# A decoder layer on one core: the router's products taken together near the end, and matmuls in idle time at the seam

**Trace summary.** How to read it: one execution, slowest core, us unless ns; L and a number is a source line. 1 busy time by engine, 2 the same in 40 slices (tenths; PEclk the granted TensorE clock), 3 DMA queues, 4 the chain that set the end, 5 groups by cost and what they waited for, 6 DMA issues and landing times.

```text
span 633.7 us, 10574 instructions
## 1 busy us (share of the span) xinstructions
PE 602.4 (95%) x3088; PEld 467.4 (74%) x3088; DVE 492.4 (78%) x1378; ACT 308.3 (49%) x521; POOL 226.5 (36%) x293
## 2 busy tenths in 40 slices
PE   9999899999999999999999998879999999999785
PEld 7787788888888888888888886647667676765452
DVE  5687777777777777777777878788989989998486
ACT  6755553544544444444445436434545455442326
POOL 1571111111110210210210203565877868765445
PEclk9999999999999999999999999889999999999988
DMA  8610001001001000001010005653344443422007
GB/s 360 215 50 2 18 17 34 17 18 34 17 17 33 17 17 34 15 18 24 9 33 17 17 18 166 172 144 105 103 134 117 120 127 102 113 74 55 9 1 266
DMA packets 23811, 45.23 MB, mean 71 GB/s; under 512 B 5248, under 2 KB 6144, under 8 KB 23776
## 3 DMA queue, kind: packets, MB, share of 16 engines
q1 hardware_dynamic: 23776, 44.82, 23.4%
HBM read 23.31 MB, written 4.19 MB: 43 GB/s over the span
## 4 chain that ended last, share of the span: by engine, by line
PE 67%; DVE 19%; ACT 4%; issue 4%; POOL 3%; DMA 2%; DVEq 0%; SPq 0%; POOLq 0%; ACTq 0%
PE ps L433 16%; PE ps L435 16%; PE ps L434 16%; PE ps L762 5%; DVE spec L1241 4%; PE ps L641 3%; DVE picked L1272 3%; DVE cross L1232 2%; PE ps L802 2%; ACT side L1513 2%; PE ps L445 2%; PE ps L731 2%; PE ps L819 1%; PE ps L771 1%; PE ps L744 1%
## 5 line engine op out<-in xcount | busy, mean ns | idle before, releaser
L1513 ACT ACTIVATE side<-mag,search 128x1376 int8<-128x1376 f32 x64 | 92.4, 1443 | 79.1 <-DVE search L977 41.0
L1727 POOL TENSOR_TENSOR stl<-x_all,sth 128x512 fp32r<-128x512 f32 x15 | 20.3, 1350 | 169.9 <-ACT sth L1478 152.9
L433 PE MATMUL ps<-wdh,sth 128*128 128x512 f32 (+1 forms) x176 | 72.8, 414 | 2.4 <-ACT sth L1506 1.3
L435 PE MATMUL ps<-wdh,stl 128*128 128x512 f32 (+1 forms) x176 | 70.3, 399 | 0.0
L434 PE MATMUL ps<-wdl,sth 128*128 128x512 f32 (+1 forms) x176 | 69.9, 397 | 0.0
L433 PE MATMUL ps<-wgh,sth 128*128 128x512 f32 (+1 forms) x180 | 68.2, 379 | 0.5 <-issue 0.5
L434 PE MATMUL ps<-wgl,sth 128*128 128x512 f32 (+1 forms) x180 | 66.9, 372 | 0.0
L433 PE MATMUL ps<-wuh,xsh 128*128 128x512 f32 (+1 forms) x180 | 66.7, 371 | 0.0
L435 PE MATMUL ps<-wuh,xsl 128*128 128x512 f32 (+1 forms) x180 | 66.7, 371 | 0.0
L435 PE MATMUL ps<-wgh,stl 128*128 128x512 f32 (+1 forms) x180 | 66.7, 370 | 0.0
L434 PE MATMUL ps<-wul,xsh 128*128 128x512 f32 (+1 forms) x180 | 66.6, 370 | 0.0
(11 more groups left out here) (229 smaller groups left out, 1482.4 us busy)
## 6 DMA issues: line engine op xcount, KB each, us to landing
vhat<-vhat SPq DMA_DIRECT2D x32, 256.0 KB, 3.7
x_all<-xT_dram SPq DMA_DIRECT2D x16, 256.0 KB, 2.6
x_all<-x_dram SPq DMA_DIRECT2D x16, 256.0 KB, 2.6
cx<-ctx_in_dram SPq DMA_DIRECT2D x16, 256.0 KB, 2.8
khat<-vhat SPq DMA_DIRECT2D x32, 128.0 KB, 2.0
khat<-vhat SPq DMA_DIRECT2D x64, 64.0 KB, 2.0
out_dram<-tout SPq DMA_DIRECT2D x16, 256.0 KB, 2.1
x_all<-w_gateT_dram SPq DMA_DIRECT2D x4, 688.0 KB, 6.1
```

Source lines behind the costliest of these rows:

```text
L433: nc.tensor.matmul(out_ap, lhsT=a[0], rhs=b[0], start=start, stop=False)
L435: return nc.tensor.matmul(out_ap, lhsT=a[1], rhs=b[0], start=False, stop=stop)
L1513: nc.scalar.activation(side[:], mag[:, p], ACT.Sign, bias=thr[:], scale=-1.0, accum_out=balance[:]).then_inc(balanced, 1)
L1727: return nc.gpsimd.tensor_tensor(out_ap, raw, hi.bitcast(F32), ALU.subtract)
```

**Starting point.**

| what | value |
|---|---|
| median of 3 runs (lowest, highest) | 635.52 us (635.40, 635.57) |
| the profiled execution: its time, its span | 635.61 us, 633.7 us |
| mean granted TensorE clock | 0.984 |
| busy: PE, DVE, ACT, POOL | 602.4, 492.4, 308.3, 226.5 us |
| PE busy in 440 to 480 us and in 596 to 634 us | 39.31 of 40, 27.36 of 38 us |
| the router's product L811: 32 passes, median | 252 ns |
| the two copies of z, L1628 and L1629: 16 each, median | 260 and 258 ns |
| the addition base(3), L731, two passes at 599.36 us | 1.63 us |
| POOL's late addition L1845, at 608.16 us | 1.24 us |

**Computes.**

```python
x = _layernorm(x + attn(x))          # gated MLP, half of the activations set to zero
x = _layernorm(x + xattn(x, ctx))    # autocorrelation: FFT products, the 8 best delays per channel
H = einsum('btd,od->bto', x, W) + b
z = einsum('btd,dr->btr', x, A)
anchors = arange(1, T, 2)
delta_slice = einsum('bar,er->bae', z[:, anchors], LiMEs)      # the router's small product
H_scale = max(abs(H[:, anchors, :8])); d_scale = max(abs(delta_slice))   # over all tokens
logits = 0.5 * H_slice / H_scale + 0.5 * delta_slice / d_scale
weights = normalised(softmax(logits) * sigmoid(...))
p_mix = repeat(weights, 2) @ LiMEs
x = _layernorm(x + H + (z * p_mix) @ Bmat * 0.5)
```

**Patch.** The router's products no longer stand in each iteration. They read their rows of `z_all`, so the copy to `zt` is gone. Tiles 0 to 13 come in iteration 17, where the addition base(2) stood; tiles 14 and 15 in the last iteration. All write into one PSUM bank and are copied once, as 128 columns. base(2) moves to the end of iteration 17 and base(3) behind the last tile's large product. Ten small matmuls are added in iteration 2 before its delayed sum, and four between the first spectra and the last MLP tile's transposes. GpSimd's addition for the last tile moves behind its spreading of the mix rows.

```diff
@@ -203,7 +203,6 @@
         spec = sb("spec", [P, 2, 2, D])
         x2 = sb("x2", [P, D])
         x2t = [sb(f"x2t{h}", [P, KD, P], F32R) for h in "hl"]
-        zt = sb("zt", [P, P])
         hraw = sb("hraw", [P, D])
         parts = sb("parts", [P, 2 * NT, E])
         z_all = sb("z_all", [P, NT, P])
@@ -233,6 +232,7 @@
         ps_last = [ps[:, g % 8] for g in range(NT)]
         ps_max, ps_scale, ps_mixt = ps[0:2, 5, 0:P], ps[:, 5, 0:2], ps[:, 5, 0:P]
         ps_first8 = ps[:, 6, 0:E]
+        ps_ds = ps[:, 3, 0:NT * E]
         ps_last_z = ps[0:2 * R, 5, 0:P]
 
 
@@ -309,7 +309,6 @@
         x2t_hi = sem("x2t_hi")
         x2t_lo = sem("x2t_lo")
         z_done = sem("z_done")
-        z_copied = sem("z_copied")
         z_kept = sem("z_kept")
         z_spread = [sem("z_spread0"), sem("z_spread1")]
         ds_done = sem("ds_done")
@@ -717,10 +716,11 @@
                     pe.wait_ge(*((crossed, NT),
                                  (spec_ready, 2 * NT),
                                  (vhat_copied, 2 * NT),
-                                 (wgt_ready, NT))[g])
+                                 (ds_kept, 1))[g])
                 elif g == 4:
                     pe.wait_ge(h_kept, 2 * NT - 2)
-                    pe.wait_ge(ds_kept, NT)
+                    pe.wait_ge(x2t_lo, NT)
+                    pe.wait_ge(z_kept, NT - 1)
                 elif g < 8:
                     pe.wait_ge(zp_ready, (3, 4, 2)[g - 5])
                 else:
@@ -766,7 +766,7 @@
                 def turn_x2():
 
                     pe.wait_ge(x2_ready, m - 2)
-                    wait(pe, ds_kept, m - 3)
+                    wait(pe, z_kept, m - 3)
                     for k in range(KD):
                         mm = nc.tensor.transpose(ps_small[:, k * P:(k + 1) * P], x2[:, k * P:(k + 1) * P], ident[:])
                     mm.then_inc(x2t_done, 1)
@@ -802,13 +802,12 @@
                         mm = nc.tensor.matmul(ps_h, lhsT=x2t[1][:, k], rhs=wfs[0][:, k], start=False, stop=(k == KD - 1))
                     mm.then_inc(h_done, 1)
 
-                def ffn_d():
-
-                    if isinstance(m, int) and m == 3:
-                        pe.wait_ge(small_in, 16 * SMALL_LOADS)
-                    pe.wait_ge(z_copied, m - 2)
-                    pe.wait_ge(z_kept, m - 2)
-                    nc.tensor.matmul(ps_small[:, P:P + E], lhsT=zt[0:2 * R], rhs=lime_t[0:2 * R], start=True, stop=True).then_inc(ds_done, 1)
+                def router_rows(tiles):
+
+                    pe.wait_ge(z_kept, tiles.stop)
+                    for g in tiles:
+                        mm = nc.tensor.matmul(ps_ds[:, g * E:(g + 1) * E], lhsT=z_all[0:2 * R, g], rhs=lime_t[0:2 * R], start=True, stop=True)
+                    mm.then_inc(ds_done, 1)
 
                 def delayed_sum(back=1):
 
@@ -842,19 +841,21 @@
                     delayed_sum(2)
                     weight_spectra()
                     ffn_h_low()
-                    base(2)
+                    pe.wait_ge(small_in, 16 * SMALL_LOADS)
+                    pe.wait_ge(wgt_ready, NT)
+                    router_rows(range(NT - 2))
                     turn_x2()
                     delayed_sum()
                     ffn_z()
                     ffn_h_high()
-                    ffn_d()
                     ffn_h_low()
+                    base(2)
                     return
                 if isinstance(m, int) and m == NT + 2:
                     turn_x2()
+                    router_rows(range(NT - 2, NT - 1))
                     last_z_and_first8()
-                    ffn_d()
-                    base(3)
+                    router_rows(range(NT - 1, NT))
                     return
                 if b:
                     correlation()
@@ -877,11 +878,11 @@
                     ffn_z()
                 if a and not (isinstance(m, int) and (m == 2 or m + 1 >= NT)):
                     long_spectra(m + 1, 1 - p)
-                if d:
-                    ffn_d()
                 if c and isinstance(m, int) and m == NT:
                     base(0)
                 elif c:
+                    if isinstance(m, int) and m == 2:
+                        keep_warm(ps_small, ident[:], ident[:], 10)
                     delayed_sum()
 
             pe.wait_ge(zeroed, 1)
@@ -898,6 +899,7 @@
             pe.wait_ge(scaled, NG * NT)
             long_spectra(0, 0)
             iteration2(*FIRST2[0])
+            keep_warm(ps_corr, ident[:], ident[:], 4)
             iteration1(*LAST1[0])
             phase2(pe, iteration2)
 
@@ -911,6 +913,7 @@
 
             pe.wait_ge(h_copied, NT - 1)
             ffn_h_part(ps_h[:, E:], slice(E, D), h_done)
+            base(3)
             base(1)
 
             pe.wait_ge(tail_step, 20 + NT)
@@ -1348,7 +1351,7 @@
 
             dve.wait_ge(h_kept, 2 * NT - 2)
             dve.wait_ge(h_last, 1)
-            dve.wait_ge(ds_kept, NT)
+            dve.wait_ge(ds_kept, 1)
             flat_h, flat_d = (parts[:, k * NT:(k + 1) * NT].rearrange("p g e -> p (g e)") for k in range(2))
             did(nc.vector.scalar_tensor_tensor(magnitudes[:], parts[:], -1.0, parts[:], ALU.mult, ALU.max))
             settle()
@@ -1623,9 +1626,7 @@
 
                 def copy_z():
                     act.wait_ge(z_done, m - 2)
-                    wait(act, ds_done, m - 3)
                     z = ps_last_z if isinstance(m, int) and m == NT + 2 else ps_small[0:2 * R, 0:P]
-                    nc.scalar.copy(zt[0:2 * R], z).then_inc(z_copied, 1)
                     nc.scalar.copy(row_of(z_all[0:2 * R], m - 3), z).then_inc(z_kept, 1)
 
                 def copy_h():
@@ -1634,8 +1635,8 @@
                     nc.scalar.copy(hraw[:], ps_h).then_inc(h_copied, 1)
 
                 def keep_ds():
-                    act.wait_ge(ds_done, m - 2)
-                    nc.scalar.copy(row_of(parts, m + (NT - 3)), ps_small[:, P:P + E]).then_inc(ds_kept, 1)
+                    act.wait_ge(ds_done, 3)
+                    nc.scalar.copy(parts[:, NT:2 * NT].rearrange("p g e -> p (g e)"), ps_ds).then_inc(ds_kept, 1)
 
                 if c:
                     copy_wt()
@@ -1664,7 +1665,7 @@
                     act.wait_ge(small_in, 16 * SMALL_LOADS)
                     for w in was:
                         nc.scalar.copy(w[:, :, 0:R], wa_raw[:]).then_inc(ffn_hi, 1)
-                if d:
+                if isinstance(m, int) and m == NT + 2:
                     keep_ds()
 
 
@@ -1841,15 +1842,15 @@
             nc.gpsimd.memset(minus_one[:], -1.0).then_inc(preset, 1)
             phase2(pool, iteration2)
 
-            pool.wait_ge(h_copied, NT)
-            nc.gpsimd.tensor_tensor(x1_all[:, NT - 1, E:], hraw[:, E:], x1_all[:, NT - 1, E:], ALU.add).then_inc(h_kept, 1)
-            pool.wait_ge(h_kept, 2 * NT - 1)
             pool.wait_ge(mixt_copied, 1)
             for j in range(2, NT // BATCH):
                 nc.gpsimd.tensor_tensor(mix_rows[:, j * BATCH:(j + 1) * BATCH], mixt[:].unsqueeze(1).to_broadcast([P, BATCH, P // 2]),
                                         blocks[:, j * BATCH:(j + 1) * BATCH].unsqueeze(2).to_broadcast([P, BATCH, P // 2]),
                                         ALU.mult).then_inc(mix_spread_late, 1)
             pool.wait_ge(mix_spread_late, 2)
+            pool.wait_ge(h_copied, NT)
+            nc.gpsimd.tensor_tensor(x1_all[:, NT - 1, E:], hraw[:, E:], x1_all[:, NT - 1, E:], ALU.add).then_inc(h_kept, 1)
+            pool.wait_ge(h_kept, 2 * NT - 1)
 
             def mix_low(j):
                 pool.wait_ge(zp_hi, j + 1)
```

**Forecast.** The prediction gave each place its own limit: TensorE's wait and clock at the seams, VectorE's loop in steady tiles, the last tiles' delays. Gains 2.1 + 0.7 + 0.3 + 0.2 = 3.3 us turn 635.5 into 632.2 us, range 630.0 to 634.3.

**Outcome.** The edit hardly moved the run time (+0.35%).

The change made the kernel slower: over fast runs of both kernels in one session its time is 1.0035 times that of before, with an interval of 1.0018 to 1.0052. That is 2.2 us of 635.5 (1.1 to 3.3). The medians of the 12 executions each, 635.55 and 639.40 us, lie further apart.

What follows compares the result with a forecast made beforehand.

Steps and rivals of the forecast that it cites:

- The seam: TensorE's 3.50 us wait before iteration 2's delayed sum: ten idle-time matmuls should hold the clock, a gain of 2.1 us.
- The first seam: Earlier half-clock stretch, worth 1.3 us of matmuls: four products may not be enough to prevent it; gain taken as 0.7 us.
- The steady tiles: Twelve router products save TensorE 2.5 us, but the correlation waits for VectorE's cross product: only about 0.3 us returned.
- The end: Last tiles: fourteen router products, 2.9 us, replace a 1.0 us addition, delay up to 0.8 us; net gain 0.2 us.
- GpSimd's late addition: Now just before the low halves: with the wider copy it takes back most of a 0.3 to 0.5 us gain.
- The reverse side: Clock held at neither seam, products and POOL's later addition delay the last tiles 0.8 and 0.3 us: 636.6 us; slower 0.04.

**Why the prediction was wrong.**

The prediction was 632.2 us with 0.87 for faster; the kernel became 2.2 us slower. The main cause is the block of fourteen router products in front of the second last tile's transposes: from the last weights' transposes to the last tile's transposes the changed kernel takes 17.5 us where the kernel before takes 13.8. Of these 3.7 us, 1.5 are the length of the block, by which the second last tile's transposes start later. Another 1.4 come from the granted clock, which falls from 1.00 to 0.50 in the middle of the block and stays there for some 6.8 us, and 0.8 from the addition base(2), two passes of 512 columns on TensorE, which had stood in the block's place and now delays the last tile. With the fourteen products left out, the kernel took 3.7 us less than the changed one by whole times (the intervals leave 2 to 5), and 2.3 us less by the traces from the last weights' transposes on.

**The seam.** The prediction said that ten idle-time matmuls keep the clock, that the delayed sum returns from 3.68 to 1.94 us, and that the correlation, back at 2.05 us, then waits for VectorE's cross product, 2.1 us in all. The first weights' transposes behind it start 2.2 us earlier (427.55 against 429.77 us), of which 0.2 were there already ahead of it, so 2.0 us are of this seam, with exactly these durations. The ten products left 1.07 us of the wait empty, where the prediction had about 1.2 (3.50 less its own 2.4 is 1.1). With the idle-time matmuls of both seams alone the kernel takes 1.9 us less than before (ratio 0.9970, 0.9954 to 0.9986). This step held.

**The first seam.** It was taken at 0.7 us, and this term was too large by 0.5 us. The clock did hold there and the first correlation started 1.4 us earlier, at 404.97 against 406.36 us. But the next weights' transposes then waited 0.61 us for GpSimd's weights and started only 0.2 us earlier, at 416.41 against 416.62. The gain had gone into a wait for another engine, which the prediction had not looked for.

**The steady tiles.** The prediction returned only 0.3 of the 2.5 us that TensorE saves, since VectorE's loop through the cross product does not contain the router product. Thirteen periods, from the transposes at 427.55 to those at 571.16 us, take 143.61 us, against 143.91 before: 0.3 us. With the router products kept in each tile, and only the seam changed, they take 143.92. This step held too.

**The end.** This is the step that failed: "I count 0.2 us" as a gain, with a delay of up to 0.8 us at the block, GpSimd's additions as late, and no term for the clock. From the last weights' transposes to the end the changed kernel took 4.1 us more instead (56.06 against 51.94), 3.7 of them up to the last tile's transposes, and 0.5 behind the first output, where ScalarE and VectorE now waited for a store. Four things were different.

- The block takes 3.57 us up to the next instruction, not 2.9: 0.255 us a product, where one alone in a steady tile took 0.21. With the block in two halves and the clock at 1.00 throughout it was 0.236 us a product, so more than half of the difference is not of the clock. The normalised tile was there at 585.69 us, so the transposes waited 1.6 us for TensorE.
- The clock fell within the block, though the profile shows TensorE busy without a gap. The delayed sum, eight passes of 512 columns behind the transposes, took 3.68 in place of 1.94 us, and the small product with A and part of the large one were slower too. The prediction had read the falls of the clock at the seam as an effect of idle time, and so had none here, where TensorE is never idle. With base(2) between seven and seven of the same products, the clock stayed at 1.00, the delayed sum took 1.94 us, and the whole kernel took about as long as before (ratio 1.0002, 0.9984 to 1.0020), 2.1 us less than the changed one. So the seam's gain was then used up without any fall of the clock there, by the length of the block and of base(2) in front of the second last tile (8.84 in place of 6.51 us from the last weights' transposes).
- GpSimd's additions were not as late. In the kernel before, VectorE waited for one of them until 591.50 us, 0.7 us after the delayed sum. In the changed kernel it had ended at 588.95, and the delayed sum, at half clock, only at 592.00. So the addition hid none of the delay of TensorE.
- base(2) was taken for a cost that the block replaces. In its old place it had cost nothing, as TensorE then still waited 1.10 us for ScalarE, and the clock stayed at 1.00. Without base(2) and without the block, that stretch lost the clock as well, after 2.1 us of idle time. In its new place it delayed the last tile's transposes by 0.8 us, as these were ready at 595.94 us and started at 596.76.

The Trainium skill, in "TensorE: Matmul & The Clock Gate", section "What's actually happening", says that a gate sets the clock according to how busy the array has recently been, with one level for idle and one for busy. The traces agree on the two levels, 0.50 and 1.00 of 2.4 GHz. In the changed kernel the clock fell to the lower one while the profile showed TensorE busy in every window, with passes of 64 rows and 8 columns.

**GpSimd's late addition** was thought to take back what the other moves at the end gain. By the traces it is about neutral. Beside the softmax chain it made VectorE's mixw product take 0.95 us instead of 0.29; beside the low halves it makes VectorE's subtraction for the second batch take 1.49 us instead of 0.68. Put back, it changed the stretch from the last transposes to the first output by 0.2 us, and the whole from the last weights' transposes on by 0.4; by whole times the kernel was then 1.4 us faster than the changed one, within the intervals of both. The Trainium skill, in "SBUF — State Buffer", section "SBUF: two separate sides", describes a pair of ports that VectorE and GpSimd lock against each other for a whole instruction. The stretched operations began after the addition and ended after it, which agrees; the port itself no run here shows.

The reverse side was named in the prediction, but with the block costing 0.8 us and with no gain at the seam, for 636.6 us. The actual path was the opposite: the full gain at the seam and a loss between the last weights' and the last tile's transposes of 3.7 us, more than four times as large as the 0.8.

**What to carry to other kernels.**

Work gathered out of a loop is cheaper only where it lands on idle time that is long enough, and what stands there already may be holding the clock. Before many small matmuls are put together, a fall of the granted clock behind them should have a term in the sum, though TensorE is busy: here 28 such passes were followed by 0.50, and the same passes with two of 512 columns between them by 1.00. And what the other engines waited for in the old place has to be looked up, since it decides how much of a delay shows. An engine's saving in a pipeline is worth only what the other engine's loop leaves: here 0.3 of 2.5 us.

**What the runs showed of the hardware.**

TensorE's clock fell while its profile showed 100% busy: 28 passes of 64 rows and 8 columns, 3.6 us without a gap, were followed by 0.50 just as 2.1 us without any matmul were in the same place. The kernel with the late addition back has the same block, and the clock fell in it too. Fourteen such passes (1.7 us), then 1.1 us of base(2), then fourteen more left it at 1.00. Near the end, behind the same instructions, the fall came 3.4 to 6.5 us after the start of the last tile's transposes in four kernels, so the instructions alone do not fix its place.

The three kernels with the block fetch one 16 KB piece more of instructions than those without, and it falls into the transfer of the results. The DMA queues of the changed kernel in the stretch from 612 us on:

```profile
q1 hardware_dynamic: 2304, 4.20, 39.9%
q8 instruction: 1, 0.02, 0.3%
q14 instruction: 3, 0.02, 0.3%
```

In these three the slowest store took 4.0 to 4.5 us, and ScalarE waited 0.8 to 1.3 us for a free output buffer; in the three without it the slowest took 3.0 us and nothing waited. The end moved little by it, by 0.0 to 0.5 us from the first output on. That the fetch is the cause was not tried by itself.
